# TensorE's order inside one attention step: the second tile's transposes split around the first tile's products, and the V projection ahead of the output projection

## The chip, the core and the metric

The kernel runs on one core of a Trainium2 chip (trn2). A core has five engines that run their own instruction streams and meet only at semaphores: TensorE (PE: matrix products and transposes into the eight PSUM banks; its weight loads are listed apart as PEld), VectorE (DVE), ScalarE (ACT), GpSimd (POOL) and SyncE (SP, here a queue of DMA starts). The metric is the device time of one execution in microseconds, as the median of several runs.

## The reference, cut to what matters

The work is one block: layer norm, cross attention with 16 heads of 8 over 128 sequences of 64 tokens, a gated residual, a second layer norm, then eight experts with the best two of each token, plus a shared expert. The change touches only the attention.

```python
def _L0_xattn_ref(x, encoder_output, mask, WQ, WK, WV, WO):
    q = (x @ WQ).reshape(b, s, H, DK).transpose(0, 2, 1, 3)
    k = (encoder_output @ WK).reshape(b, s, H, DK).transpose(0, 2, 1, 3)
    v = (encoder_output @ WV).reshape(b, s, H, DK).transpose(0, 2, 1, 3)
    scores = jnp.einsum('bhqd,bhkd->bhqk', q, k) / SQRT_DK
    scores = jnp.where(m != 0, NEG, scores)
    attn = jax.nn.softmax(scores, axis=-1)
    ctx = jnp.einsum('bhqk,bhkd->bqhd', attn, v).reshape(b, s, d)
    return ctx @ WO

x = x + jnp.tanh(g_xattn[0]) * _L0_xattn_ref(_layernorm(x, axis=-1), ctx_1024, ...)
x = x + jnp.tanh(g_ffn[0]) * _L0_ffn_ref(_layernorm(x, axis=-1), ...)
```

## The kernel before, in words

The 8192 tokens are 32 units of two tiles of 128 tokens. The first half of the time (to about 290 us) is the attention together with the routing; the second half runs the experts over gathered rows, and a short end adds their results to the output. The change is in the first half.

The attention is a software pipeline, `step(n)` for n = -2 to 31, written out by hand for each engine in that engine's own program order. Nothing reorders it: an engine issues its instructions as written and waits where a semaphore says so. One step of the pipeline works on several units at once: e = n + 2 (projections), i = n (scores), u = n - 1 (the softmax's transposes and the products with V), w = n - 2 (output projection and residual), v = n - 3 (second layer norm, gate logits). When a group of units is complete, `ranks(g)` also places its rows for the experts; a group is four units at first, then two, then one.

TensorE's part of a step, in order: the scores of unit i (L478, L485); the transposes of the second tile's probabilities, PH, in two halves (L500, into PSUM banks T[0] and T[1]); the transposes of the attention output A (L586) and of the normalised rows STAGE (L590), both into bank M0; the Q and K projections into bank M1 (L599, L600); the transposes of the first tile's probabilities, PL, again in two halves (L500, T[0] and T[1]); the products of one tile's probabilities with V, `p_v(u, 1)`, into M0 (L510); `ranks(g)` if there is a group (L518 to L523), the output projection WO (L624) and the gate logits (L629), all into T[1]; the other tile's products `p_v(u, 0)` (L510) into M0; and last the V projection `values(e)` (L537) into M1.

ScalarE empties the banks. Its part of a step, in order: `p_out` 0 and 1 (T[0] and T[1] with PH into PT), the copy of A's transposes into AT, that of the normalised rows into X2T, that of Q and K into QK, `p_out` 2 and 3 (T[0] and T[1] with PL into PT), two exponentials (L798), four copies of V into VX, and `normalise` (L852), which writes the rows that L590 transposes in the next step.

VectorE takes the maxima and differences of the scores (L968 to L976), then waits for WO and the logits (`t1_ready`), adds the logits' bias (L1106) and the residual (L1110), takes the residual's statistics (L959, L963), chooses the experts, and scales the products with V (L1060, L1062, which writes A). GpSimd turns the statistics into scales (L1235 to L1250), for which `normalise` waits, and sends rows with indirect DMAs. SyncE's queue loads the next inputs; its load of XCT waits for `v_ready`, which the V projection signals.

Three waits in the code matter for the order. WO waits until all four PT copies of the unit are out (`pt_out` 4u + 4), as it writes into T[1]. `p_v(u, 1)` waits until AT and X2T are copied, as it writes into M0. The V projection waits until QK is copied, as it writes into M1:

```python
def p_out(u, c):
    act.wait_ge(t_ready, 4 * u + c + 1)
    if c == 0 and u >= 1:
        act.wait_ge(pv_ready, u)
    copy(PT[:, c, :], T[c % 2][:, :]).then_inc(pt_out, 1)
```

Of the kernel before, what the change touches and what calls it, by code (L numbers as in the profile page):

```python
# [85 lines left out]
def is_unit(n):  # L86
    return 0 <= n < UNITS
# [34 lines left out]
def build_program(nc, x, inputs_t, mask, attention_w, shared_w, experts, consts, dest_rows, pad_rows, out):  # L122
# [7 lines left out]
    with ctx:  # L130
# [45 lines left out]
        with ExitStack() as own:  # L176
# [8 lines left out]
            PL = LATE[:, wide:2 * wide].rearrange("p (a g h k) -> p a g h k", a=2, g=4, h=HG)  # L185
# [104 lines left out]
            def count(n, first, last):  # L290

                return min(max(n - first + 1, 0), last - first + 1)
# [17 lines left out]
            def ring_of(u):  # L310
                return range(u % RING * UT, u % RING * UT + UT)

            def placing(n):

                return ENDING.get(n - 4)
# [12 lines left out]
            def ranks_first(n):  # L328

                return n >= UNITS - 2  # L330
# [138 lines left out]
            def _(pe):  # L469
# [21 lines left out]
                def turn(u, p, half):  # L491

                    for g in (2 * half, 2 * half + 1):
                        for c in range(2):
                            o = 256 * (g % 2) + 128 * c
                            if p is PH:
                                cols = PH[:, u % 2, g, 128 * c:128 * c + 128]
                            else:
                                cols = PL[:, u % 2, g, 2 * c:2 * c + 2, :]
                            last = nc.tensor.transpose(T[half][:, o:o + 128], cols, ident)  # L500
                    last.then_inc(t_ready, 1)

                def p_v(u, t):

                    for hp in range(HEADS // 2):
                        for b in range(UB):
                            q = slice(32 * b, 32 * b + 32)
                            o = 128 * (hp % 4) + 32 * b
                            c = (t * (HEADS // 2) + hp) * VW
                            last = nc.tensor.matmul(M0[q, c:c + VW], PT[:, 2 * (1 - t) + hp // 4, o:o + 32],  # L510
                                                    VX[:, u % VBUFS, b // 2, b % 2, hp, :], start=True, stop=True,
                                                    tile_position=(0, 32 * b), skip_group_check=True)
                    return last
# [11 lines left out]
                def early_ranks(g):  # L525
                    pe.wait_ge(oh_done, g.k + 1)
                    pe.wait_ge(op_done, g.k)
                    pe.wait_ge(carry_done, g.k)
                    ranks(g, LAST_RANKS).then_inc(ranks_ready, 1)

                def values(e):
                    if e >= 2:
                        pe.wait_ge(qk_out, e + 1)
                    elif e == 1:
                        pe.wait_ge(v_out, 4)
                    for t in range(UT):
                        last = nc.tensor.matmul(VALUES[min(e, 2)][:, t * DIM:(t + 1) * DIM], XCT[:, e % 2, 1, t * TILE:(t + 1) * TILE], WV,  # L537
                                                start=True, stop=True)
                    last.then_inc(v_ready, 1)
# [18 lines left out]
                def step(n):  # L558
                    e, f, i, u, w, v = n + 2, n + 1, n, n - 1, n - 2, n - 3
                    g = placing(n)  # L560
                    if is_unit(i):
                        pe.wait_ge(kb_in[i % 2], 16 * HG * (i // 2 + 1))
                        pe.wait_ge(qk_out, i + 1)
                        if i >= 1:
                            pe.wait_ge(sub_done, 2 * i)
                        else:
                            pe.wait_ge(setup, CASTS_READY)
                        scores(i)
                    if i == 0:
                        values(1)  # L570
                    if ranks_first(n):
                        pe.wait_ge(v_out, 4 * UNITS)
                        early_ranks(g)
                    if is_unit(u):
                        pe.wait_ge(exp_done, 2 * u + 1)
                        if u >= 1:
                            pe.wait_ge(pt_out, 4 * u - 1)
                        turn(u, PH, 0)
                    if n >= 3:
                        pe.wait_ge(resid, count(n - 1, 2, UNITS + 1))  # L580
                    if is_unit(u):
                        turn(u, PH, 1)
                    if is_unit(w):
                        pe.wait_ge(norm_done, w + 1)
                        for t in range(UT):
                            last = nc.tensor.transpose(M0[:, t * TILE:(t + 1) * TILE], A[:, t, :], ident)  # L586
                    if is_unit(v):
                        pe.wait_ge(xn2_done, v + 1)
                        for t, s in enumerate(ring_of(v)):
                            last = nc.tensor.transpose(M0[:, UTOK + t * TILE:UTOK + (t + 1) * TILE], STAGE[:, 0, s, 0:DIM], ident)  # L590
                    if is_unit(w) or is_unit(v):
                        last.then_inc(turned, 1)
                    if is_unit(e):
                        pe.wait_ge(t_in[e % 2], 16 * (e // 2 + 1))
                        if e >= 3:
                            pe.wait_ge(v_out, 4 * e)
                        elif e >= 1:
                            pe.wait_ge(qk_out, e)
                        nc.tensor.matmul(M1[:, 0:UTOK], WQ[:, :], XCT[:, e % 2, 0, :], start=True, stop=True)  # L599
                        nc.tensor.matmul(M1[:, UTOK:2 * UTOK], WK, XCT[:, e % 2, 1, :], start=True, stop=True).then_inc(qk_ready, 1)  # L600
                    if is_unit(u):
                        pe.wait_ge(exp_done, 2 * u + 2)
                        pe.wait_ge(filled, u + 1)
                        for half in range(2):
                            pe.wait_ge(pt_out, 4 * u + 1 + half)
                            turn(u, PL, half)
                    if is_unit(u):
                        if is_unit(w):
                            pe.wait_ge(at_out, w + 1)
                        if is_unit(v):  # L610
                            pe.wait_ge(x2t_out, v + 1)
                        pe.wait_ge(pt_out, 4 * u + 2)
                        pe.wait_ge(v_out, 4 * max(u + 1, 2))
                        p_v(u, 1)
                        pe.wait_ge(pt_out, 4 * u + 4)
                    if g and not ranks_first(n):
                        pe.wait_ge(oh_done, g.k + 1)
                        if g.k >= 1:
                            pe.wait_ge(carry_done, g.k)
                        last = ranks(g)  # L620
                    if is_unit(w):
                        pe.wait_ge(at_out, w + 1)
                        for t in range(UT):
                            last = nc.tensor.matmul(T[1][:, t * DIM:(t + 1) * DIM], AT[:, t * TILE:(t + 1) * TILE], WO, start=True,  # L624
                                                    stop=True)
                    if is_unit(v):
                        pe.wait_ge(x2t_out, v + 1)
                        for t in range(UT):
                            last = nc.tensor.matmul(LOGITS[:, t * EXPERTS:(t + 1) * EXPERTS],  # L629
                                                    X2T[:, v * UTOK + t * TILE:v * UTOK + (t + 1) * TILE], GW, start=True, stop=True)  # L630
                    if g or is_unit(w) or is_unit(v):
                        last.then_inc(t1_ready, 1)
                    if is_unit(u):
                        p_v(u, 0).then_inc(pv_ready, 1)
                    if is_unit(e) and e != 1:
                        values(e)

                run(step)


# [747 lines left out]
```

## Time and profile before

| | us |
|---|---|
| median of 3 runs | 578.9 (574.01 to 579.9) |
| the profiled execution | 578.63 |
| its span, from the first to the last instruction | 576.7 |
| TensorE busy | 481.7 (84%) |
| VectorE busy | 417.4 (72%) |
| ScalarE busy | 326.6 (57%) |
| GpSimd busy | 328.4 (57%) |
| granted TensorE clock, mean | 0.928 |

The share of busy time is an average over stages that have different limits. A row of the timeline merges neighbouring instructions of one kind on one engine; where a row says [0.31 <-ACT STAGED L852], the engine sat idle for 0.31 us before it, and what ended the idle time was ScalarE's instruction on line 852. PE rows are products, PEld rows the weight loads that run ahead of them. "issue" is idle time that nothing in the profile explains.

### The profile page before, as it was taken

The page shows a single profiled execution, that of the slowest core. Times are in us where ns is not written, and L with a number is a line of the kernel's source. Part 1 is how long each engine was busy: PE and PEld are TensorE (multiplying, and loading weights), DVE is VectorE, ACT ScalarE, POOL GpSimd, SP SyncE. Part 2 cuts the span into 40 slices and gives each one's busy share as a digit, 9 for nine tenths or more (in the row PEclk, how much of TensorE's full clock was granted, in tenths as well). Part 3 has the DMA queues.
Part 4 walks back from the last instruction along what each step waited for, and adds up shares of the span by engine and source line. Part 5 has one row for each costly group of instructions (what it writes and reads, how often), then busy time and mean ns, then how long its engine had stood idle before and what let it go on. Part 6 is the DMA issues. An engine that isn't in the chain of part 4 may idle for free. (4 is left out here: it accounts for less than half of the span.)

```text
span 576.7 us, 21941 instructions
## 1 busy us (share of the span) xinstructions
PE 481.7 (84%) x8749; PEld 411.2 (71%) x8749; DVE 417.4 (72%) x1291; ACT 326.6 (57%) x777; POOL 328.4 (57%) x478
## 2 busy tenths in 40 slices
PE   5599999889998999889968697999999999999000
PEld 3477777777776777777747486999999999998000
DVE  4677888788887888789895475666766666766275
ACT  2667777768676777677745232555555555555000
POOL 2112137657476477767786831777777777677300
PEclk9989999999998999799987589999999999999655
DMA  5412323424324233433211379565766676621498
GB/s 158 138 41 68 91 71 96 130 75 141 89 88 138 82 102 112 123 92 110 74 49 54 117 227 303 193 210 173 218 214 218 193 226 196 199 79 52 169 389 343
DMA packets 60934, 84.18 MB, mean 146 GB/s; under 512 B 11056, under 2 KB 36656, under 8 KB 60688
## 3 DMA queue, kind: packets, MB, share of 16 engines
q1 hardware_dynamic: 48656, 58.26, 33.5%
q0 software_dynamic: 8640, 17.84, 8.8%
q10 hardware_dynamic: 3536, 6.67, 3.2%
q8 instruction: 70, 1.15, 0.8%
q14 instruction: 32, 0.26, 0.2%
HBM read 52.32 MB, written 24.02 MB: 132 GB/s over the span
## 5 line engine op out<-in xcount | busy, mean ns | idle before, releaser
L1297 POOL DMA_INDIRECT expert_results<-YW,XB x142 | 136.2, 959 | 64.9 <-issue 33.7
L1219 POOL DMA_INDIRECT routed_rows<-STAGED,IDX x128 | 127.2, 994 | 39.7 <-issue 36.6
L786 ACT ACTIVATE PT<-BANKS 128x512 f32<-128x512 f32 x128 | 71.0, 616 | 8.2 <-PE BANKS L500 7.4
L500 PE MATMUL BANKS<-CST,LATE 128*128 128x128 f32 x512 | 71.2, 284 | 0.5 <-ACT PT L786 0.5
L500 PEld LDWEIGHTS BANKS<-CST,LATE 128*128 128x128 f32 x512 | 59.7, 145 | 10.7 <-issue 7.7
L914 ACT ACTIVATE YW<-YB,XB 128x128 f32<-128x128 f32 x142 | 45.4, 390 | 37.1 <-DVE YB L1181 32.5
L510 PE MATMUL BANKS<-VX,PT 128*32 128x18 f32 x4096 | 56.5, 189 | 10.1 <-issue 9.8
L1235 POOL TENSOR_TENSOR VE<-MV,EPSV 128x4 f32<-128x4 f32 (+1 forms) x35 | 6.9, 198 | 97.9 <-DVE MV L963 97.7
L786 ACT ACTIVATE VX<-BANKS 64x128 f32<-64x128 f32 x128 | 35.2, 275 | 46.5 <-PE BANKS L537 42.6
L510 PEld LDWEIGHTS BANKS<-VX,PT 128*32 128x32 f32 x4096 | 47.6, 113 | 19.0 <-issue 17.2
L906 ACT ACTIVATE SG<-BANKS,LATE 128x256 f32<-128x256 f32 x71 | 33.6, 473 | 43.8 <-PE BANKS L744 43.6
L798 ACT ACTIVATE LATE<-LATE,RQ 128x1024 f32<-128x1024 f32 x64 | 57.5, 972 | 0.0
L1143 DVE SCALAR_TENSOR_TENSOR HS<-BANKS,SW,SGS 128x256 f32<-128x256 f32 x64 | 28.0, 480 | 39.8 <-ACT SGS L888 39.8
L968 DVE TENSOR_REDUCE MX<-BANKS 128x16 f32<-128x1024 f32 x32 | 39.1, 1221 | 23.3 <-PE BANKS L485 23.2
L1174 DVE SCALAR_TENSOR_TENSOR HT<-BANKS,LATE,SG 128x256 f32<-128x256 f32 x71 | 34.4, 484 | 24.3 <-ACT SG L906 23.8
L485 PE MATMUL BANKS<-LATE,QK 32*32 32x128 f32 (+1 forms) x2048 | 46.2, 344 | 3.9 <-issue 3.8
L852 ACT ACTIVATE STAGED<-X,NB,RS 128x128 f32<-128x128 f32 x64 | 28.1, 486 | 34.2 <-POOL RQ L1250 29.0
L743 PE MATMUL BANKS<-XCT,LATE 128*128 128x256 f32 x142 | 43.3, 387 | 4.3 <-DVE XCT L1186 3.5
L744 PE MATMUL BANKS<-XCT,LATE 128*128 128x256 f32 x142 | 42.2, 379 | 0.0
L485 PEld LDWEIGHTS BANKS<-LATE,QK 32*32 32x32 f32 x2048 | 27.6, 105 | 17.6 <-issue 7.8
L970 DVE TENSOR_TENSOR LATE<-BANKS,MX 128x1024 f32<-128x1024 f32 x32 | 39.2, 1225 | 1.1
L752 PEld LDWEIGHTS BANKS<-LATE,HT 128*128 128x128 f32 x284 | 37.3, 192 | 1.8
(128 smaller groups left out, 1032.5 us busy)
## 6 DMA issues: line engine op xcount, KB each, us to landing
LATE<-in_experts SPq DMA_DIRECT2D x71, 257.0 KB, 3.2
XB<-routed_rows SPq DMA_DIRECT2D x71, 130.0 KB, 3.3
XCT<-in_inputs_t SPq DMA_DIRECT2D x32, 256.0 KB, 3.1
STAGED<-expert_results SPq DMA_DIRECT2D x28, 256.0 KB, 6.3
X<-in_x SPq DMA_DIRECT2D x32, 128.0 KB
out<-X ACTq DMA_DIRECT2D x16, 256.0 KB, 5.5
LATE<-QK SPq DMA_DIRECT2D x126, 32.0 KB
expert_results<-YW,XB POOLq DMA_INDIRECT x142, 2.6
```

The source lines that it names most:

```text
L485: last = nc.tensor.matmul(SCORES[cols, g, t, :, k0:], QK[rows, i % 2, t * TILE + 32 * b:t * TILE + 32 * b + 32], KB[rows, i % 2, :, SEQ * ...
L500: last = nc.tensor.transpose(T[half][:, o:o + 128], cols, ident)
L510: last = nc.tensor.matmul(M0[q, c:c + VW], PT[:, 2 * (1 - t) + hp // 4, o:o + 32], VX[:, u % VBUFS, b // 2, b % 2, hp, :], start=True, sto ...
L743: nc.tensor.matmul(H[p][:, 0:ETILE], WB[:, j % SLOTS, p, 0:128], cols, start=True, stop=True)
L744: nc.tensor.matmul(H[p][:, ETILE:2 * ETILE], WB[:, j % SLOTS, p, 128:256], cols, start=True, stop=True).then_inc(h_ready, 1)
L786: return nc.scalar.activation(dst, src, ACT.Copy)
L798: nc.scalar.activation(p, p, ACT.Exp, scale=RQ[:, i % 2, t:t + 1]).then_inc(exp_done, 1)
L914: nc.scalar.activation(YW[:, (j - 1) % 2, p, a, :], YB[:, p, a, :], ACT.Copy, scale=XB[:, (j - 1) % SLOTS, p, a, DIM:DIM + 1]).then_inc(yw ...
L968: own_v.done(nc.vector.tensor_reduce(out=MX[:, 1], in_=SCORES[:, :, 1], axis=AX.X, op=ALU.max))
L970: nc.vector.tensor_tensor(PH[:, i % 2].rearrange("p g (h k) -> p g h k", h=HG), SCORES[:, :, 1], spread(MX[:, 1], 3, SEQ), ALU.subtract).t ...
L1219: nc.gpsimd.indirect_dma_start(routed[:, :], bass.IndirectOffsetOnAxis(ap=IDX[:, s, g.slots.start + t:g.slots.start + t + 1], axis=0), STA ...
L1297: nc.gpsimd.indirect_dma_start(results[:, :], bass.IndirectOffsetOnAxis(ap=XB[:, b, p, a, DIM + 1:DIM + 2].bitcast(i32), axis=0), YW[:, b ...
```

## The change

In `step(n)` of TensorE's program two things move. The transposes of the first tile's probabilities were two halves in a row, with the products `p_v(u, 1)` behind both; now the products stand between the halves. And the V projection `values(e)` was the last thing in a step; now it stands behind the second half of the transposes and ahead of the wait for `pt_out` 4u + 4, so ahead of the ranks, WO and the logits. The steps e = 0 and 1 keep their special cases, and the part written apart for the last unit is not changed. No instruction is added or removed, and the other engines' programs are the same.

```diff
--- before.py
+++ after.py
@@ -601,10 +601,8 @@
                     if is_unit(u):
                         pe.wait_ge(exp_done, 2 * u + 2)
                         pe.wait_ge(filled, u + 1)
-                        for half in range(2):
-                            pe.wait_ge(pt_out, 4 * u + 1 + half)
-                            turn(u, PL, half)
-                    if is_unit(u):
+                        pe.wait_ge(pt_out, 4 * u + 1)
+                        turn(u, PL, 0)
                         if is_unit(w):
                             pe.wait_ge(at_out, w + 1)
                         if is_unit(v):
@@ -612,6 +610,10 @@
                         pe.wait_ge(pt_out, 4 * u + 2)
                         pe.wait_ge(v_out, 4 * max(u + 1, 2))
                         p_v(u, 1)
+                        turn(u, PL, 1)
+                    if is_unit(e) and e != 1:
+                        values(e)
+                    if is_unit(u):
                         pe.wait_ge(pt_out, 4 * u + 4)
                     if g and not ranks_first(n):
                         pe.wait_ge(oh_done, g.k + 1)
@@ -632,8 +634,6 @@
                         last.then_inc(t1_ready, 1)
                     if is_unit(u):
                         p_v(u, 0).then_inc(pv_ready, 1)
-                    if is_unit(e) and e != 1:
-                        values(e)
 
                 run(step)
```

TensorE's program before, in a step without a group (the unit's second batch of eight transposes on L500, then the products on L510, WO on L624, the logits on L629, the products of the other tile, and the V projection on L537; the names in brackets are the semaphores that an instruction waits for):

```order
L500 MATMUL BANKS<-CST,LATE 128x128 x3
L500 MATMUL BANKS<-CST,LATE 128x128 [waits pt_out]
L500 MATMUL BANKS<-CST,LATE 128x128 x3
L510 MATMUL BANKS<-VX,PT 32x18 [waits pt_out,v_out,x2t_out,at_out]
L510 MATMUL BANKS<-VX,PT 32x18 x31
L624 MATMUL BANKS<-AW,AT 128x128 [waits at_out,pt_out]
L624 MATMUL BANKS<-AW,AT 128x128
L629 MATMUL BANKS<-AW,X2T 128x8 [waits x2t_out]
L629 MATMUL BANKS<-AW,X2T 128x8
L510 MATMUL BANKS<-VX,PT 32x18 x32
L537 MATMUL BANKS<-AW,XCT 128x128 [waits qk_out]
L537 MATMUL BANKS<-AW,XCT 128x128
```

The two halves of the transposes stand together, and the V projection is behind all products.

The same place in TensorE's program after the change (the lines of WO and the logits are now L626 and L631):

```order
L500 MATMUL BANKS<-CST,LATE 128x128 x3
L510 MATMUL BANKS<-VX,PT 32x18 [waits pt_out,v_out,x2t_out,at_out]
L510 MATMUL BANKS<-VX,PT 32x18 x31
L500 MATMUL BANKS<-CST,LATE 128x128 x4
L537 MATMUL BANKS<-AW,XCT 128x128 [waits qk_out]
L537 MATMUL BANKS<-AW,XCT 128x128
L626 MATMUL BANKS<-AW,AT 128x128 [waits at_out,pt_out]
L626 MATMUL BANKS<-AW,AT 128x128
L631 MATMUL BANKS<-AW,X2T 128x8 [waits x2t_out]
L631 MATMUL BANKS<-AW,X2T 128x8
L510 MATMUL BANKS<-VX,PT 32x18 x32
L478 MATMUL BANKS<-TRI,IB 128x8x32 [waits sub_done,qk_out,kb_in0]
```

The first 32 products stand between four transposes and four transposes, the V projection stands ahead of WO, and the scores (L478) follow the last products at once. The second half of the transposes carries no wait of its own any more.

## Rows read from the trace of the kernel before

**Rows 1.** The page's part 1: busy us, share of the span, instructions.
```profile
PE 481.7 (84%) x8749; PEld 411.2 (71%) x8749; DVE 417.4 (72%) x1291; ACT 326.6 (57%) x777; POOL 328.4 (57%) x478
```

**Rows 2.** Busy time in one stretch: length, five engines, clock, DMA share, GB/s.
```profile
40.00:288.00 248.00, 227.36 (x6304) 186.38 (x6307) 208.30 (x735) 182.29 (x414) 147.57 (x256) 0.98 0.33 98
```

**Rows 3.** Source line L590: duration min/median/max in ns, first and last start.
```profile
L590 PE MATMUL BANKS<-CST,STAGED x54: 272/273/361, 40.1 to 281.5; 128*128 128x128 f32 x54
```

**Rows 4.** Waits between 20 and 288 us: total us, times, longest us.
```profile
ACT VX L786 <- PE BANKS L537: 41.1, 28, 3.1
...
ACT STAGED L852 <- POOL RQ L1250: 20.6, 23, 1.4
...
PEld BANKS L590 <- ACT STAGED L852: 7.7, 20, 0.7
...
PEld BANKS L624 <- ACT PT L786: 4.0, 13, 0.4
...
PEld BANKS L518 <- ACT PT L786: 3.3, 9, 0.5
```

**Rows 5.** Timeline, TensorE, one step: start, us, engine, line, instruction [idle before].
```profile
167.34 0.44 PE L590 MATMUL BANKS<-CST,STAGED 128*128 128x128 f32 x2
...
168.48 1.04 PE L500 MATMUL BANKS<-CST,LATE 128*128 128x128 f32 x8
...
169.44 0.85 PE L510 MATMUL BANKS<-VX,PT 128*32 128x18 f32 x64
...
170.47 0.71 PE L624 MATMUL BANKS<-AW,AT 128*128 128x128 f32 x4 [0.17 <-ACT PT L786]
...
171.02 0.51 PE L629 MATMUL BANKS<-AW,X2T 128*128 128x8 f32 x4
...
172.66 0.71 PE L537 MATMUL BANKS<-AW,XCT 128*128 128x128 f32 x4
...
173.30 0.29 PE L478 MATMUL BANKS<-TRI,IB 32*128 32x256 bf16 x4
...
174.73 1.09 PE L500 MATMUL BANKS<-CST,LATE 128*128 128x128 f32 x8
...
176.19 0.44 PE L590 MATMUL BANKS<-CST,STAGED 128*128 128x128 f32 x2
```

**Rows 6.** Timeline, ScalarE, the same step.
```profile
167.31 1.08 ACT L786 ACTIVATE PT<-BANKS 128x512 f32<-128x512 f32 x2
...
168.54 0.41 ACT L786 ACTIVATE X2T<-BANKS 128x256 f32<-128x256 f32 x1
168.80 0.63 ACT L786 ACTIVATE QK<-BANKS 128x512 f32<-128x512 f32 x1
...
169.28 1.14 ACT L786 ACTIVATE PT<-BANKS 128x512 f32<-128x512 f32 x2
...
173.40 1.17 ACT L786 ACTIVATE VX<-BANKS 64x128 f32<-64x128 f32 x4 [1.36 <-PE BANKS L537]
...
175.26 0.88 ACT L852 ACTIVATE STAGED<-X,NB,RS 128x128 f32<-128x128 f32 x2 [0.68 <-POOL RQ L1250]
```

**Rows 7.** Timeline, VectorE and GpSimd, the same step.
```profile
171.56 0.17 DVE L1106 TENSOR_TENSOR LM<-BANKS,AW 128x16 f32<-128x16 f32 x1 [0.61 <-PE BANKS L629]
...
175.03 0.20 POOL L1250 TENSOR_TENSOR RQ<-RS,NM 128x2 f32<-128x2 f32 x1
```

**Rows 8.** Timeline, TensorE: the same products in an earlier step.
```profile
151.12 0.74 PE L510 MATMUL BANKS<-VX,PT 128*32 128x18 f32 x64
```

**Rows 9.** Timeline, TensorE and ScalarE, a step with a long pause.
```profile
182.49 0.38 PE L510 MATMUL BANKS<-VX,PT 128*32 128x18 f32 x22 [1.63 <-issue]
...
184.74 0.88 ACT L852 ACTIVATE STAGED<-X,NB,RS 128x128 f32<-128x128 f32 x2
...
187.42 0.38 PE L590 MATMUL BANKS<-CST,STAGED 128*128 128x128 f32 x2
```

**Rows 10.** Busy time, two microseconds inside that step (columns as in the second group).
```profile
184.00:186.00 2.00, 2.00 (x66) 1.15 (x41) 0.19 (x1) 1.71 (x6) 1.35 (x3) 0.50 0.52 138
```

## The prediction, made before the changed kernel had run

> **What bounds the kernel now.** The page's busy shares come first [rows 1]: TensorE 84%, VectorE 72%. They suggest a kernel that TensorE's own stream limits. The change touches only the attention, so the table of stretches comes next: between 40 and 288 us TensorE is busy 227.36 of 248.00 us at a mean clock of 0.98 [rows 2]. That leaves 20.6 us, spread over some 27 steps. The row of L590, the transposes of the normalised rows, gives the step's length: 54 matmuls, two a step, first at 40.1 and last at 281.5 us, so 27 steps and (281.5 - 40.1) / 26 = 9.28 us each [rows 3].
>
> The list of waits says what TensorE stands for [rows 4]. In 20 of the 27 steps the weight load of L590 waits for `normalise` of ScalarE, 7.7 us in all. Behind the products, WO (13 steps, 4.0 us) or the ranks (9 steps, 3.3 us) wait for the last PT copy. ScalarE in turn waits 41.1 us for the V projection (28 times) and 20.6 us for GpSimd's scale ahead of `normalise` (23 times).
>
> So I follow one step through the timeline, from L590 at 167.34 to L590 at 176.19 us, 8.85 us [rows 5 to 7]. It is a closed loop in which each part waits for the one before:
> - ScalarE works with hardly a gap: PT 0 and 1 from 167.31, AT, X2T from 168.54, QK from 168.80, PT 2 and 3 from 169.28 to 170.42 [rows 6].
> - WO starts at 170.47, 0.05 after the last copy, and 3.13 after L590. The logits start at 171.02 and end at 171.53 [rows 5].
> - VectorE, idle for 0.61, starts at 171.56; its residual and statistics lead to GpSimd's last scale, 175.03 to 175.23 [rows 7].
> - ScalarE's `normalise` waits 0.68 for it, runs 175.26 to 176.14 [rows 6], and L590 starts 0.05 later.
>
> The loop is 3.13 us to WO, 1.06 to the end of the logits and 4.66 back to L590: 8.85. Everything that TensorE does between 171.53 and 176.19 (products of the other tile, V, scores, four transposes and more) lies beside the loop. The V projection is there now, so it costs the loop nothing.
>
> **The change, part by part.** Nothing is added or removed. I work out when WO starts, with T = 168.48, the start of the PL transposes, as zero.
>
> *Now.* Eight transposes end at T + 1.04, the products start at T + 0.96, and WO at T + 1.99 [rows 5]. A half is four transposes: the next work can start 0.48 behind its start, and its results are there 0.08 later, at 0.56. The copies of one PT take 1.14 / 2 = 0.57. ScalarE is free for PT 3 only at 169.28 + 0.57 = 169.85, T + 1.37, when the transposes have been done for 0.33 us [rows 6].
>
> *After, products first.* The first half ends at T + 0.56. The products need X2T, which ends at 168.95, T + 0.47 [rows 6], so I start them at T + 0.56, behind the half. They take 0.85 here [rows 5], and the next work begins about 0.77 behind their start, by the same 0.08. The second half then runs from T + 1.33 and its results are there at T + 1.89, instead of T + 1.04. It is 0.85 later, and only 0.33 of that was spare. PT 2 gets no earlier, since ScalarE reaches it behind QK, as now. PT 3 runs from T + 1.92 to T + 2.49, and WO can start at T + 2.54.
>
> *After, V ahead of WO.* V waits for the QK copy, which ends at 168.80 + 0.63 = 169.43, T + 0.95: long past. V starts at T + 1.33 + 0.48 = T + 1.81 and takes 172.66 to 173.30, 0.64, till the next work starts [rows 5]: T + 2.45. It lies under the PT 3 copy, so it adds nothing to the 2.54. Without that cover it would add its 0.64 to the loop, where it had been free.
>
> Sum for a step: 2.54 - 1.99 = +0.55 us up to WO. Behind WO the loop's 1.06 + 4.66 are the same instructions in the same order. VectorE's start moves to 172.11 and L590 to 176.74. The other engines' queues can bear it: ScalarE's exponentials start about 0.55 later, its V copies find V there and no longer wait 1.36 us, and `normalise` still waits for the scale, which is now 0.55 later. SyncE's next load of XCT, queued for `v_ready`, gets free sooner. TensorE gets to the scores at 173.30 + 0.55 - 0.64 = 173.21 and then waits longer at L590, some 1.0 us in place of 0.3.
>
> *Bounds of one step.* Below: products as short as 0.74 [rows 8] give 0.11 less, +0.44. Above: no row shows transposes straight behind such products; if TensorE stood still there for as long as it does ahead of WO, 0.17 [rows 5], it is +0.72. I take +0.55, as the row of this step is the mean kind.
>
> *The whole.* In 22 of 27 steps `normalise` sets L590's start within 0.1 us: 22 x 0.55 = 12.1. In five, TensorE arrives later than `normalise` ends, by about 0.1, 0.5, 1.7, 2.2 and 0.35 us. The step of 187.42 is one, 1.8 us after `normalise` (184.74 + 0.88 = 185.62): a pause of 1.63 us before 182.49, in the products that lie beside the loop [rows 9], then a stretch at half clock [rows 10]. There the 0.55 vanishes in that slack, and TensorE is about 0.1 earlier. These five give +0.5 together. Two steps at the edges give at most 1.1; I take 0.5. Sum +13.1. The profiled execution took 578.63 us (span 576.7 and 1.9 around it), and the median is 578.9, the same within 0.05%. 578.63 + 13.1 = 591.7; I say 591.5. The second half and the end are not touched.
>
> One rule of the Trainium skill speaks for the change: Perfetto Trace Analysis, "Matmuls" (under "Optimizing Tensor Performance"), advises rotating independent groups of matmuls through different PSUM banks, so that the emptying of one bank overlaps the next group. V into its own bank during the PT 3 copy is that. By the rule the waits at WO and the ranks go away, as in rival A; by the rows the step gets 0.55 longer, because that wait is a place on the loop and not on a full TensorE.
>
> **The rivals.**
>
> *A. Faster: TensorE's stream is the bound.* If TensorE's order of work sets the step, the V projection fills the wait behind the products. The gain is 4.0 + 3.3 = 7.3 us [rows 4]: 571.3 us. For it speaks the 84%. Against it: L590 waits in 20 of 27 steps, and TensorE's time behind the logits is beside the loop. It needs the second half's transposes to end by T + 1.37, and the products would have to take 0.33 us or less, where the shortest row has 0.74. Chance 0.07.
>
> *B. Within 1%: the slack swallows it.* TensorE's unexplained pauses fall, as now, mostly in the other tile's products. If they grow, as XCT's load now starts sooner and more steps end like the five above, the added 0.55 costs nothing in those. With 15 of 27 steps of that kind 12 x 0.55 = 6.6 is left, less 0.1 for each of the 15: 578.6 + 5.1 = 583.7 us. Against it: only five of 27 are so now. Chance 0.10.
>
> *C. Slower still: the clock.* TensorE idles more in each step. In the step with the pause the granted clock is 0.50 between 184 and 186 us, that is 1.2 instead of 2.4 GHz [rows 10]; L590 comes at 187.42, 11.23 us after 176.19 [rows 5, 9]. Over the 8.85 of an undisturbed step that is 2.4 us. Longer waits might bring three more such steps, on top of the 13.1: 591.7 + 3 x 2.4 = 598.9. Against it: the added wait is 0.7 us a step, where the pause was 1.63. Chance 0.12. The Trainium skill, TensorE: Matmul & The Clock Gate, "What's actually happening", says that the low clock is the default and activity lifts it; by that rule more idle time is a risk of this kind.
>
> *D. My forecast:* slower by 8 to 19 us through the chain PT 3, WO, statistics, `normalise`. Chance 0.71.
>
> **How the numbers follow.** About 1%, 5.8 us, is what a measurement of this kernel can tell from no change. D and C are slower: 0.83, of which I give 0.01 to within 1%. B is within 1%. A is faster. So faster 0.07, same 0.11, slower 0.82. The likeliest case's own range: 22 x 0.44 + 1 = +10.7 to 22 x 0.72 + 1 = +16.8, and a few us for pauses that fall elsewhere, so 587 to 597. To leave out no more than 2 in 10 the range goes down to 583, which takes in B, and up to 600, which takes in C: 583 to 600.
>
> **What would show it.** In the changed kernel's timeline the undisturbed step from L590 to L590 should be 9.4 us instead of 8.85, with WO 3.7 after L590 instead of 3.13, and still directly behind a PT copy. The distance from the end of the logits to L590 should stay 4.66. L590's wait should rise from 7.7 to over 20 us in all, and ScalarE's wait for the V projection should all but vanish. VectorE's wait for the logits should grow by half a microsecond a step. If WO starts at or before 3.13, the step that places the second transposes is wrong. If the distance from logits to L590 shrinks, the loop is not closed as I say. If more long pauses or more stretches at half clock appear, C holds a part.

## The result and the profile after

The changed kernel takes 592.95 us (median of 10 runs, 590.61 to 597.1), the kernel before 578.09 us (10 runs beside them): a ratio of 1.0267, 95% interval 1.0229 to 1.0305. The profiled execution has a span of 590.9 us, 14.2 more than before. The experts' first product on L743 starts at 362.7 us instead of 348.9, so 13.8 of the 14.2 us arise ahead of the experts. Of all the kernels below only e4 had executions in a slower state, two of four; its ratio goes by the other two, and its profile is of a slower one.

The same stretch as [rows 2], in the changed kernel (columns as there):

```profile
40.00:288.00 248.00, 212.88 (x5970) 172.65 (x5958) 194.19 (x684) 172.52 (x390) 140.24 (x243) 0.99 0.33 95
```

TensorE is busy 212.88 us where it was busy 227.36, at 0.99 of the clock: a less full engine and not a slower one. The source line of the normalised rows' transposes, as in [rows 3]:

```profile
L590 PE MATMUL BANKS<-CST,STAGED x52: 272/273/330, 37.7 to 282.6; 128*128 128x128 f32 x52
```

These are 52 matmuls, 26 steps, where 54 had fitted: (282.6 - 37.7) / 25 = 9.80 us a step, against 9.28. The waits between 20 and 288 us, as in [rows 4]:

```profile
ACT STAGED L852 <- POOL RQ L1250: 58.3, 26, 2.8
...
DVE LM L1106 <- PE BANKS L631: 23.6, 16, 2.0
PEld BANKS L590 <- ACT STAGED L852: 19.4, 23, 1.5
...
PEld BANKS L586 <- DVE A L1062: 11.2, 11, 1.6
...
PEld BANKS L626 <- ACT PT L786: 7.3, 16, 0.8
...
PEld BANKS L518 <- ACT PT L786: 4.8, 10, 0.7
```

The wait of L586, the transposes of A, for VectorE is not in [rows 4]. In the kernel before it is

```profile
PEld BANKS L586 <- DVE A L1062: 2.9, 5, 0.8
```

TensorE's wait at L590 has gone from 7.7 to 19.4 us, the one at L586 from 2.9 to 11.2, and ScalarE's wait for GpSimd's scale from 20.6 to 58.3. ScalarE's wait for the V projection, 41.1 us before, is no longer in the list. The waits for the last PT copy, which the V projection was to cover, are not gone: 7.3 and 4.8 us, where they were 4.0 and 3.3. One step on TensorE, to be laid beside [rows 5]:

```profile
144.50 0.44 PE L590 MATMUL BANKS<-CST,STAGED 128*128 128x128 f32 x2 [1.07 <-ACT STAGED L852]
...
145.63 0.60 PE L500 MATMUL BANKS<-CST,LATE 128*128 128x128 f32 x4
...
146.21 0.79 PE L510 MATMUL BANKS<-VX,PT 128*32 128x18 f32 x64
...
146.93 0.66 PE L500 MATMUL BANKS<-CST,LATE 128*128 128x128 f32 x4
...
147.42 0.61 PE L537 MATMUL BANKS<-AW,XCT 128*128 128x128 f32 x4
...
148.27 0.71 PE L626 MATMUL BANKS<-AW,AT 128*128 128x128 f32 x4 [0.24 <-ACT PT L786]
...
148.82 0.51 PE L631 MATMUL BANKS<-AW,X2T 128*128 128x8 f32 x4
...
150.02 0.29 PE L478 MATMUL BANKS<-TRI,IB 32*128 32x256 bf16 x4
...
153.07 0.38 PE L586 MATMUL BANKS<-CST,A 128*128 128x128 f32 x2
...
154.04 0.33 PE L590 MATMUL BANKS<-CST,STAGED 128*128 128x128 f32 x1 [0.59 <-ACT STAGED L852]
```

The same step on ScalarE, beside [rows 6]:

```profile
145.70 0.41 ACT L786 ACTIVATE X2T<-BANKS 128x256 f32<-128x256 f32 x1
145.96 0.63 ACT L786 ACTIVATE QK<-BANKS 128x512 f32<-128x512 f32 x1
...
146.44 0.65 ACT L786 ACTIVATE PT<-BANKS 128x512 f32<-128x512 f32 x1
...
147.62 0.60 ACT L786 ACTIVATE PT<-BANKS 128x512 f32<-128x512 f32 x1 [0.53 <-PE BANKS L500]
...
149.77 1.15 ACT L786 ACTIVATE VX<-BANKS 64x128 f32<-64x128 f32 x4
...
153.11 0.88 ACT L852 ACTIVATE STAGED<-X,NB,RS 128x128 f32<-128x128 f32 x2 [2.19 <-POOL RQ L1250]
```

And VectorE and GpSimd, beside [rows 7]:

```profile
149.36 0.17 DVE L1106 TENSOR_TENSOR LM<-BANKS,AW 128x16 f32<-128x16 f32 x1 [1.94 <-PE BANKS L631]
...
152.88 0.20 POOL L1250 TENSOR_TENSOR RQ<-RS,NM 128x2 f32<-128x2 f32 x1
```

WO (now L626) starts 3.77 us behind L590 instead of 3.13. The chain is to be read backward from it. The last PT copy, 147.62 to 148.22, waited 0.53 us for the second half of the transposes, which started only at 146.93, behind the products of 146.21. Before, the two PT copies ran without a gap. The V projection (147.42) lies under that copy and costs nothing. From the logits' start to the next L590 it is 5.22 us; it was 5.17 in [rows 5]. So the step is 9.54 us, and TensorE, which is through with the transposes of A at 153.45, waits 0.59 us for `normalise`.

Over the 26 steps from the first L590 the medians are:

| | before | after |
|---|---|---|
| L590 to WO | 3.13 | 3.91 |
| logits to the next L590 | 5.30 | 5.21 |
| step | 9.05 | 9.70 |
| step, mean | 9.28 | 9.79 |

Each step taken beside the same step of the kernel before, WO comes 0.57 to 1.12 us later behind L590, 0.70 in the mean. The part behind WO is the same in most steps; its mean is shorter by 0.19, as the long pauses of TensorE and the stretches at half clock in it are fewer. The two together are the 0.51 us of the mean step.

### The profile page after: what moved, and what is told of

Same layout as the page of the kernel before. It is cut to its first block and busy times, and to the rows that moved or that the text cites. A ratio compares the mean times of both kernels' runs of the same rounds, so it can differ in the third digit from the quotient of the medians.

```text
span 590.9 us, 21941 instructions
## 1 busy us (share of the span) xinstructions
PE 478.9 (81%) x8749; PEld 406.9 (69%) x8749; DVE 416.3 (70%) x1291; ACT 327.2 (55%) x777; POOL 328.4 (56%) x478
## 5 line engine op out<-in xcount | busy, mean ns | idle before, releaser
L786 ACT ACTIVATE PT<-BANKS 128x512 f32<-128x512 f32 x128 | 74.4, 605 | 24.0 <-PE BANKS L500 22.7
L500 PE MATMUL BANKS<-CST,LATE 128*128 128x128 f32 x512 | 79.1, 290 | 0.3 <-ACT PT L786 0.3
L500 PEld LDWEIGHTS BANKS<-CST,LATE 128*128 128x128 f32 x512 | 59.9, 147 | 11.3 <-issue 7.4
L510 PE MATMUL BANKS<-VX,PT 128*32 128x18 f32 x4096 | 53.2, 189 | 6.4 <-issue 4.9
L510 PEld LDWEIGHTS BANKS<-VX,PT 128*32 128x32 f32 x4096 | 46.0, 112 | 15.1 <-issue 9.8
L798 ACT ACTIVATE LATE<-LATE,RQ 128x1024 f32<-128x1024 f32 x64 | 56.0, 925 | 0.0
L743 PE MATMUL BANKS<-XCT,LATE 128*128 128x256 f32 x142 | 43.3, 387 | 4.3 <-DVE XCT L1186 3.5
L485 PE MATMUL BANKS<-LATE,QK 32*32 32x128 f32 (+1 forms) x2048 | 44.4, 343 | 2.1 <-issue 2.0
L752 PE MATMUL BANKS<-LATE,HT 128*128 128x128 f32 x284 | 37.5, 275 | 0.0
```

What stands on the lines that cost most here:

```text
L485: last = nc.tensor.matmul(SCORES[cols, g, t, :, k0:], QK[rows, i % 2, t * TILE + 32 * b:t * TILE + 32 * b + 32], KB[rows, i % 2, :, SEQ * ...
L743: nc.tensor.matmul(H[p][:, 0:ETILE], WB[:, j % SLOTS, p, 0:128], cols, start=True, stop=True)
L752: last = nc.tensor.matmul(YP[p][:, a * DIM:(a + 1) * DIM], HT[:, (j - 1) % 2, p, a * 128:a * 128 + 128], WB[:, (j - 1) % SLOTS, p, 256:384 ...
L786: return nc.scalar.activation(dst, src, ACT.Copy)
L798: nc.scalar.activation(p, p, ACT.Exp, scale=RQ[:, i % 2, t:t + 1]).then_inc(exp_done, 1)
```

## The experiments

Ratios are to the kernel before, run on the same chip, with the 95% interval. L590 and WO keep their names below; the line numbers in some kernels are one to four higher. "Long pauses" are idle times of TensorE of more than 0.25 us ahead of a row and ended by "issue", added up over the timeline from 20 to 308 us, in the one profile that there is of each kernel. The expectations count them to 296 us only: 12.9 us for the kernel before.

| kernel | median us | ratio (interval) | L590 to WO, median | long pauses us (count) |
|---|---|---|---|---|
| changed kernel | 592.95 | 1.0267 (1.0229 to 1.0305) | 3.91 | 6.4 (9) |
| e1 split only | 594.29 | 1.0301 (1.0258 to 1.0343) | 3.95 | 4.1 (5) |
| e2 V only | 580.93 | 1.0078 (1.0045 to 1.0110) | 3.56 | 15.9 (19) |
| e3 before, products twice | 614.67 | 1.0625 (1.0573 to 1.0677) | - | 37.7 (41) |
| e4 changed, products twice | 616.43 and 625.57 | 1.0760 (1.0659 to 1.0861) | - | 31.8 (18) |
| e5 before, filler | 572.70 | 0.9906 (0.9874 to 0.9937) | 3.13 | 4.2 (6) |
| e6 changed, filler | 591.58 | 1.0213 (1.0160 to 1.0266) | 3.91 | 4.7 (6) |
| e7 before, early release | 575.97 | 0.9962 (0.9927 to 0.9997) | 3.13 | 14.1 (15) |
| e8 changed, early release | 591.59 | 1.0203 (1.0145 to 1.0261) | 3.94 | 9.4 (10) |
| e9 before, QK behind PT 3 | 573.49 | 0.9916 (0.9876 to 0.9956) | 3.02 | 15.4 (15) |
| e10 filler and early release | 571.83 | 0.9872 (0.9798 to 0.9946) | - | 4.6 (6) |
| e11 one filler, early release | 569.37 | 0.9830 (0.9766 to 0.9893) | 3.13 | 6.6 (12) |
| e12 QK, one filler, release | 566.02 | 0.9787 (0.9751 to 0.9822) | 3.02 | 7.2 (14) |

The kernel before has 14.8 us in 17 long pauses by the same count.

### e1 and e2: each half of the change alone

e1 keeps V last in the step and only splits the transposes:

```diff
-                        for half in range(2):
-                            pe.wait_ge(pt_out, 4 * u + 1 + half)
-                            turn(u, PL, half)
+                        pe.wait_ge(pt_out, 4 * u + 1)
+                        turn(u, PL, 0)
...
                         p_v(u, 1)
+                        turn(u, PL, 1)
```

> Only the first half of the change: the products p_v(u, 1) stand between the two halves of the PL transposes, and the V projection stays last in the step. Loop theory (the step is the loop PT 3 copy, WO, logits, statistics, scale, normalise, L590): PT 3 waits for the late second half just as in the changed kernel, so WO is again about 3.7 us behind L590 and the time is that of the changed kernel, 591 to 594 us. Rival (the loss comes from V ahead of WO, the split costs nothing): 578 us, WO 3.13 us behind L590.

594.29 us, 1.0301 (591 to 594 us were expected): the whole loss, and WO again far behind L590. One step on TensorE:

```profile
146.71 0.44 PE L590 MATMUL BANKS<-CST,STAGED 128*128 128x128 f32 x2 [0.67 <-ACT STAGED L852]
...
148.42 0.79 PE L510 MATMUL BANKS<-VX,PT 128*32 128x18 f32 x64
149.14 0.65 PE L500 MATMUL BANKS<-CST,LATE 128*128 128x128 f32 x4
150.48 0.71 PE L624 MATMUL BANKS<-AW,AT 128*128 128x128 f32 x4 [0.69 <-ACT PT L786]
...
156.25 0.44 PE L590 MATMUL BANKS<-CST,STAGED 128*128 128x128 f32 x2 [0.58 <-ACT STAGED L852]
```

WO starts 3.77 us behind L590, as in the changed kernel, after 0.69 us of idling for the PT copy. V ahead of WO is not there, and the time is that of the changed kernel within the intervals: the split alone is the cause.

e2 leaves the transposes together and only moves `values(e)` to the place ahead of the wait for `pt_out` 4u + 4:

```diff
                         p_v(u, 1)
+                    if is_unit(e) and e != 1:
+                        values(e)
+                    if is_unit(u):
                         pe.wait_ge(pt_out, 4 * u + 4)
...
-                    if is_unit(e) and e != 1:
-                        values(e)
```

> Only the second half of the change: V ahead of the wait for the fourth PT copy, both halves of the transposes together as before. Loop theory: V starts at T + 1.73 and ends at T + 2.37 (T is the start of the PL transposes) where WO could start at T + 1.99, so the step gets 0.3 to 0.4 us longer: +7 to +10, 585 to 588 us. Rival (TensorE's stream is the bound and V fills its wait): 571 us. Rival (V's 0.64 us lie on the loop in full): 595 us.

580.93 us, 1.0078: slower by less than 1%, with the sign of the loop theory, but half of the size. One step:

```profile
162.19 0.44 PE L590 MATMUL BANKS<-CST,STAGED 128*128 128x128 f32 x2
...
163.33 1.04 PE L500 MATMUL BANKS<-CST,LATE 128*128 128x128 f32 x8
164.29 0.98 PE L510 MATMUL BANKS<-VX,PT 128*32 128x18 f32 x64
165.20 0.71 PE L537 MATMUL BANKS<-AW,XCT 128*128 128x128 f32 x4
165.75 0.61 PE L627 MATMUL BANKS<-AW,AT 128*128 128x128 f32 x4
166.19 0.51 PE L632 MATMUL BANKS<-AW,X2T 128*128 128x8 f32 x4
```

V, straight behind the products, costs 0.55 us until WO starts, not 0.64. The logits follow WO by 0.44 us and not by 0.55, which is seen only with V straight ahead of WO: e12 below, where WO follows the products without a wait, has 0.55. So the logits start 4.00 us behind L590 where they had started 3.68: +0.32 in this step and +0.09 in the first ones, where the products take 0.74.

### e3 and e4: more TensorE work beside the loop, by doubled products

```diff
+                        p_v(u, 0)
                         p_v(u, 0).then_inc(pv_ready, 1)
```

> The kernel before with the last products of a step, p_v(u, 0), issued twice (the same values written again): 0.75 us more TensorE work a step, beside the loop. Loop theory: the slack at L590, 0.35 us in 20 of 27 steps, hides a part; 22 x 0.4 + 5 x 0.75 = +12.6, about 591 us. Rival (TensorE's stream is the bound): 31 x 0.75 = +23, 601 us.

> The changed kernel with p_v(u, 0) issued twice, the same 0.75 us. Loop theory: TensorE waits about 1.0 us at L590 in most steps, so nearly all is hidden; only the few steps with a long pause show it: +0 to +4 over the changed kernel's 593, so 593 to 597 us, much less than the same edit adds to the kernel before. Rival (TensorE's stream is the bound): +23 over 593, 616 us.

The loop theory missed both times: 614.67 us for e3, and 616.43 and 625.57 us for e4. It is also more than a full TensorE would explain for e3 (601) and for one of the two executions of e4 (616). The waits of e3 between 20 and 288 us:

```profile
PE BANKS L510 <- issue: 20.5, 25, 2.2
...
PE BANKS L485 <- issue: 13.5, 13, 1.6
```

These pauses were 9.8 us in 14 at L510 for the kernel before. The doubled products bring the profile's count of instructions from 21941 to 25909, so 128 more in each of 31 steps that had some 470 on TensorE, and with them come pauses that no semaphore in the profile ends. The edit changed two things at once, work and number of instructions, and so doesn't answer the question it was made for. That TensorE runs short of instructions in these pauses would fit, but is not shown.

### e5 and e6: more TensorE work with few instructions

The extra matmuls write columns of M0 that nothing reads, and count 8 instructions a step in the profile (22189 in all).

```diff
+                        for _ in range(2):
+                            nc.tensor.matmul(M0[:, 288:512], WO, CST[:, 0:224], start=True, stop=True)
                         p_v(u, 0).then_inc(pv_ready, 1)
```

> The kernel before with two extra fp32 matmuls of 224 columns (into columns of M0 that nothing reads afterwards) ahead of p_v(u, 0): about 0.76 us more TensorE work a step, beside the loop, with few instructions (the doubled products had shown many more pauses than the kernel before). Loop theory: the slack of 0.35 us at L590 hides about half, 22 x 0.4 = +9 and five pause steps x 0.75 = +4 at most: 586 to 590 us. Rival (TensorE's stream is the bound): 29 x 0.76 = +22, 599 us.

> The changed kernel with the same two extra matmuls ahead of p_v(u, 0). Loop theory: the changed kernel waits 1.0 us at L590, so the 0.76 us is hidden but for the few steps with a long pause: +0 to +2 over the changed kernel, 592 to 595 us. Rival (TensorE's stream is the bound): +22, 614 us.

e6 is as the loop theory has it, 591.58 us (592 to 595 were expected): the work disappears in TensorE's waits, at L590 (from 19.4 to 13.0 us) and at L586 (from 11.2 to 4.5 us), and in part in fewer pauses. e5 came out at 572.70 us, faster than without the extra work, which neither theory had. One step of e5:

```profile
175.92 0.42 PE L590 MATMUL BANKS<-CST,STAGED 128*128 128x128 f32 x2
...
179.03 0.71 PE L624 MATMUL BANKS<-AW,AT 128*128 128x128 f32 x4 [0.17 <-ACT PT L788]
179.58 0.51 PE L629 MATMUL BANKS<-AW,X2T 128*128 128x8 f32 x4
179.95 1.00 PE L635 MATMUL BANKS<-CST,AW 128*128 128x224 f32 x4
180.88 0.74 PE L510 MATMUL BANKS<-VX,PT 128*32 128x18 f32 x64
...
184.83 0.41 PE L590 MATMUL BANKS<-CST,STAGED 128*128 128x128 f32 x2
```

From the start of the logits to that of the last products it is 1.30 us. In the kernel before it is 0.44, from the logits at 171.02 in [rows 5] to this row:

```profile
171.46 0.38 PE L510 MATMUL BANKS<-VX,PT 128*32 128x18 f32 x22
```

So 0.86 us of work are added. Yet the step is 8.91 us. In 31 steps some 27 us of work went in and the time fell by 5. TensorE's stream as the bound is thus out for the kernel before and for the changed one. The work fits because TensorE had idle time there: the wait at L590, which the prediction counted (7.7 us, with the filler 2.3), and the pauses, which it took for fixed (14.8 us, with the filler 4.2). A third part is the clock: the kernel before has three stretches at a granted clock of 0.50 between 20 and 296 us, at 30, 184 and 240 us, and e5 has none. The undisturbed steps did not get shorter: the median step is 9.15 us against 9.05, while the mean is 9.17 against 9.28. The gain lies in the few long steps. Fewer pauses and the higher clock come together in these profiles, and no run tells what each is worth, nor why the pauses are fewer.

### e7, e8 and e9: shortening the loop

e7 and e8 let `normalise` go with NB (L1244) in place of RQ (L1250):

```diff
-                    act.wait_ge(rs_done, stats_taken(w + 2))
+                    if is_unit(w + 3):
+                        act.wait_ge(nb_done, w + 1)
+                    else:
+                        act.wait_ge(rs_done, stats_taken(w + 2))
...
-                            own_p.done(ins)
+                            ins.then_inc(nb_done, 1)
```

> The kernel before, where ScalarE's normalise waits for GpSimd's NB (L1244) instead of RQ (L1250), which comes 0.15 to 0.2 us later: one link of the loop is shortened, nothing else moves. Loop theory: 22 x 0.16 = -3.5 us, about 573.5 us beside 577 of the kernel before. Rival (the step is not the loop through GpSimd): no change, 577 us.

> The changed kernel with the same earlier release of normalise. Loop theory: here the loop sets nearly every step, so 25 x 0.16 = -4 us: about 588 to 589 us. Rival (the step is not the loop through GpSimd): 592 to 593 us as the changed kernel.

In e7 `normalise` starts before RQ has ended:

```profile
175.44 0.20 POOL L1248 TENSOR_TENSOR NB<-NG,RS 128x2 f32<-128x2 f32 x1
175.59 0.20 POOL L1254 TENSOR_TENSOR RQ<-RS,NM 128x2 f32<-128x2 f32 x1
175.67 0.88 ACT L856 ACTIVATE STAGED<-X,NB,RS 128x128 f32<-128x128 f32 x2 [0.80 <-POOL NB L1248]
```

The way from the logits to L590 gets 0.15 us shorter in the undisturbed steps, 5.02 for 5.17. The time moves that way, but by less than was expected: 0.9962 for e7, an interval that ends just below 1 (575.97 us, where 573.5 was expected), and 1.0203 for e8, below the changed kernel's 1.0267 but with intervals that overlap (591.59 us, where 588 to 589 was expected). The median steps are no shorter in the profiles, 9.06 and 9.72 us against 9.05 and 9.70. The link is there; that it is worth 4 us is not shown.

e9 takes the other link, ScalarE's order between L590 and WO:

```diff
+                    if is_unit(u):
+                        for c in (2, 3):
+                            p_out(u, c)
                     if is_unit(e):
                         act.wait_ge(qk_ready, e + 1)
...
-                    if is_unit(u):
-                        for c in (2, 3):
-                            p_out(u, c)
```

> The kernel before with ScalarE's copy of Q and K moved behind PT 2 and PT 3. Loop theory, part of ScalarE: PT 3 ends some 0.25 us sooner, so WO comes up to 0.2 us sooner (the products end at T + 1.73): 22 x 0.2 = -4, 573 us, if nothing else becomes late. Rival: QK is 1.1 us later, and the four DMAs that carry K to KB start behind it (at 169.5 us where the scores start at 173.3); if their landing has less than 1.1 us to spare the scores wait and TensorE comes late to L590: up to +0.8 a step, 577 + 22 = 599 us.

573.49 us, 0.9916. A step on ScalarE, whose L590 was at 165.49 and whose WO starts at 168.51:

```profile
166.69 0.41 ACT L786 ACTIVATE X2T<-BANKS 128x256 f32<-128x256 f32 x1
167.27 1.09 ACT L786 ACTIVATE PT<-BANKS 128x512 f32<-128x512 f32 x2 [0.17 <-PE BANKS L500]
168.24 0.60 ACT L786 ACTIVATE QK<-BANKS 128x512 f32<-128x512 f32 x1
```

PT 2 and 3 end at 168.36, 2.87 us behind L590 (before: 3.08), and WO starts at 3.02, since now the products end last. The scores do not wait for the K that comes a microsecond later. This is the change's mechanism turned round: the same copy comes earlier by 0.2 us and the time falls by 4 us; with WO later by 0.6 to 0.8 us it grows by 15. The way of the 4 us is seen in the steps without a pause: the one before that L590, from 156.74, takes 8.75 us where the same step took 8.86. Over all steps the profile does not show it. It has seven pauses of more than 1 us, its median step is 9.05 us as before, and at 576.77 us the profiled execution lies above the median of 573.49.

### e10, e11 and e12: a kernel that beats both

> The kernel before with the two extra matmuls and with the earlier release of normalise together. The two extra matmuls alone gave 0.9906 of the kernel before, as the profile shows fewer long pauses of TensorE (4.2 us over 0.25 us each, where the kernel before has 12.9) and hardly any stretch at half clock. Loop theory: the extra work has used up most of the slack at L590, so the shorter loop gives only what TensorE can follow: 0 to -2 us on top, ratio 0.987 to 0.991. Rival (the pauses come and go by chance of the layout): ratio about 1.00 with long pauses again.

> As the run before, but one extra matmul a step instead of two, so 0.38 us more TensorE work instead of 0.76. Theory A (the extra work helps by giving the supply of TensorE's instructions time): the long pauses are between those of none (12.9 us) and two (4.2 us), and with more slack left at L590 the time is within 3 us of the run with two, ratio 0.985 to 0.995. Theory B (the pauses depend on where instructions lie, not on pace): the long pauses have no relation to the number of extra matmuls.

> The kernel before with the three edits that each helped: Q and K copied behind PT 2 and PT 3, normalise released by NB, and one extra matmul a step ahead of p_v(u, 0). Loop theory: each of the two shorter links counts only until TensorE's own stream (8.2 us of work, 0.4 of filler, pauses) sets L590; the run with two of them had 0.983 and steps of 8.68 us where undisturbed, so 8.5 us and 0.975 to 0.985. Rival (the links already overlap, TensorE's stream is reached): 0.983 as without the QK edit.

Here the early release is that of e7. Two matmuls with it give 571.83 us, one gives 569.37, and one with QK behind PT 3 gives 566.02 us, a ratio of 0.9787 (0.9751 to 0.9822). The intervals of neighbours in this series overlap; that the last is faster than the kernel before is clear, the order among the three is not. An undisturbed step of the last, on TensorE:

```profile
224.89 0.44 PE L591 MATMUL BANKS<-CST,STAGED 128*128 128x128 f32 x2
...
227.91 0.71 PE L625 MATMUL BANKS<-AW,AT 128*128 128x128 f32 x4
...
233.47 0.33 PE L591 MATMUL BANKS<-CST,STAGED 128*128 128x128 f32 x1
```

It takes 8.58 us, against 8.85, and the median over 26 steps is 8.85 against 9.05. The pauses were 6.6 us with one matmul and 4.6 with two, none of them above 1 us in e11. That fits a cause in the pace of the work; but it is one profile of each, e7 with no filler has 14.1, e1 with no filler has 4.1, and a layout in memory that happens to suit is not ruled out. That two were no better than one would fit the loop, as more work than TensorE has idle time for comes out at L590; the intervals do not tell the two apart.

## Why the prediction was right

- **What bounds the kernel: right.** The closed loop over ScalarE, VectorE and GpSimd sets the step. e1 makes it longer and e9 shorter by moving one link, and some 27 us more of TensorE's work (e5 and e6) do not lengthen the time.
- **The split costs the second half's lateness less 0.33 us: right, but too small for the whole.** Forecast for an undisturbed step was WO at 3.7 us, measured 3.71 in the first steps and 3.77 in the one shown. The median is 3.91, and the mean cost is 0.70 us a step and not 0.55. In 16 of the 26 steps the cost is 0.57 to 0.64 us, and in ten it is 0.71 to 1.12. In three of the ten the next work begins 0.90 us behind the products' start and not 0.77; before, such slower products lay in the spare 0.33 us. The other seven were not followed. The term "results are there at 0.56" is mis-sized: a half's results took 0.60 and 0.66 us (the rows at 145.63 and 146.93), and PT 3 took 0.60 and not 0.57.
- **V under the PT 3 copy costs nothing: right.** It ends before that copy, and e1 without it is no faster. Its price without that cover was set too high, though: e2 was expected at 585 to 588 us and measured 580.93.
- **The rest of the loop is unchanged: right.** 5.22 against 5.17 us. What the waits would do was right in kind only. VectorE's wait for the logits was to grow by half a microsecond a step; in the steps shown it is 1.94 us against 0.61, and over all L1106 waits 23.6 us in 16 waits, where it had waited 5.6 us in 9. WO is 0.64 later, and VectorE is through with its work ahead of the logits 0.69 us sooner behind L590, which fits the scores' place behind the last products, with V gone from between. TensorE's longer wait was put at L590 alone, over 20 us; it is 19.4 there and 11.2 at L586.
- **The slack in five steps: the size was too small, and made up for the one above.** WO's 0.70 us a step would be 18.2 us over 26 steps. The part behind WO gives back 0.19 a step: the long pauses fell from 14.8 to 6.4 us in the one profile of each kernel, and the stretches at half clock from three to two. 26 x 0.51 = 13.3 us is left, where the sum had 12.6. That the two are so near is luck in part: a cost that was set too low met a gain that was set too low. Whether fewer pauses belong to the change, no run shows: e1 has few as well (4.1 us), e2 has not (15.9).
- **The edges: right by compensation.** +0.5 was taken; the first L590 came 2.4 us earlier, and what lies behind the 27th 3.2 us later (span +14.2, less the 11.0 by which the 27th L590 is later). I had no reason for either. The first does not need the change: e7 and e9, with TensorE's program as before, have the first L590 at 38.41 and 36.73 us, where the kernel before has it at 40.14. The second is in part that the pipeline goes on behind the 27th: the next interval alone is 10.11 us for 9.24.
- **The rivals.** A is out by e5 and e6. B did not come: two steps have more than 1 us of slack at L590, as many as before, and ScalarE sets L590's start in nearly all others. C went the other way: the pause of 2.99 us near 28 us is 1.49, and the half clock that followed it (0.50 at 30 to 32 us) is gone. Of the later stretches at half clock, the one at 184 us stayed (now 190 to 194), the one at 240 us is gone, and one at 112 us is new. The pause of [rows 9] is 1.30 us in the changed kernel, where it was 1.63.

The forecast was 591.5 us, and 592.95 was measured, inside the range of 583 to 600.

The rule that was set against the rows, to rotate groups through PSUM banks so that emptying overlaps the next group (the Trainium skill, Perfetto Trace Analysis, "Matmuls"), did hold for V: it runs under the copy of the other bank. It gave no time, as e1 shows, because the engine that it kept busy was not the one that set the step.

## What to carry to other kernels

Before filling an engine's wait, follow one period of the pipeline until the chain closes on itself, and ask of each moved instruction whether it lies on that chain or beside it. An engine that is 90% busy can still have its step set by others; the test is cheap: add work to it beside the chain, in few instructions, and see whether the time moves. And what counts of a batch of transposes is when its last result can be fetched by the engine that is free next: here 0.33 us of lateness were free and 0.85 were not.

## What the runs showed that was not expected

- **TensorE's long pauses change with what it is given.** With 128 more instructions a step, they went from 14.8 to 37.7 us and the time up by 6%; with 8 more a step, which are about as much work in us, they went down to 4.2 us and the time fell by 1%. They are not spread at random either. Counted from the first L590 after 36 us, the kernel before, the changed one, e1, e2, e7 and e8 each have a pause of 0.98 us or more in the 8th and in the 16th step; e5 and e10, with the two matmuls, have one of 0.59 us or more in the 4th and the 12th. So the place in TensorE's program, or what is done in those steps, would seem to have a part in it. What ends these pauses, no run here tells.
- **A long pause can cost twice, and need not.** After a pause of 1.49 us instead of 2.99 near 28 us the clock stays up, and for a later one it does not: in the changed kernel TensorE's granted clock is 0.50 from 112 to 114 us, behind a pause of 1.36 us that ended at 110.88; the interval between the two L590 around it is 10.96 us instead of some 9.5. The row has the columns of [rows 2]:

```profile
112.00:114.00 2.00, 2.00 (x67) 1.30 (x36) 0.98 (x3) 1.02 (x3) 1.75 (x5) 0.50 0.42 128
```

In the kernel before, a pause of 1.64 us that ended at 109.09 is followed by no such stretch, so the length of a pause alone does not decide. In e5 two pauses are above 1 us, and between 20 and 296 us no stretch at half clock. The Trainium skill (TensorE: Matmul & The Clock Gate, "What's actually happening") says that recent activity decides on the clock; these rows agree in that each stretch at half clock before 296 us, in the kernel before and in the changed one, comes behind a pause.
